# Two layers of graph attention on one core: the shift of layer one from 512 rows, its chunk 0 in f32, layer two's tables built chunk by chunk

**Profiler page.** One profiled execution on the slowest core, in us unless ns is written; L12 is line 12 of the kernel. 1 busy time (PEld: TensorE's weight loads), 2 busy tenths in 40 slices (PEclk: granted clock), 3 DMA queues, 4 the chain that ended last, 5 costly groups with the idle time before them and its releaser, 6 DMA issues.

```text
span 754.5 us, 17078 instructions
## 1 busy us (share of the span) xinstructions
PE 692.8 (92%) x6961; PEld 558.3 (74%) x6961; DVE 653.5 (87%) x1047; ACT 585.8 (78%) x750; POOL 124.0 (16%) x90
## 2 busy tenths in 40 slices
PE   0678999999999999999999999639999999999995
PEld 0246787787787787777877777527888888888884
DVE  5689989989989979989989898679998898898893
ACT  3976878888888888888888888557896797797771
POOL 1121313421322312323213220000000000000000
PEclk9999999999999999999999999959999999999998
DMA  8195757767777767767777765425576766866810
GB/s 251 52 312 187 236 183 237 236 226 230 252 234 232 239 220 251 249 214 248 234 231 252 233 216 120 106 98 113 113 181 136 184 153 145 184 148 147 182 40 17
DMA packets 205858, 141.88 MB, mean 188 GB/s; under 512 B 135088, under 2 KB 172240, under 8 KB 205648
## 3 DMA queue, kind: packets, MB, share of 16 engines
q1 hardware_dynamic: 205136, 138.64, 62.9%
q0 software_dynamic: 640, 2.10, 0.8%
HBM read 71.50 MB, written 35.67 MB: 142 GB/s over the span
## 4 chain that ended last, share of the span: by engine, by line
PE 82%; DVE 9%; ACT 4%; issue 3%; DMA 1%; SPq 0%; POOLq 0%; POOL 0%; DVEq 0%; ACTq 0%
PE zp L538 13%; PE accs L540 13%; PE accs L463 8%; PE zp L439 7%; PE zp L435 7%; PE zp L436 7%; PE zp L437 7%; PE accs L466 6%; PE accs L465 6%; PE accs L468 5%; ACT hold L627 2%; DVE split L1030 1%; DVE mask L1029 1%; PE accs L493 1%; DVE split L895 1%
## 5 line engine op out<-in xcount | busy, mean ns | idle before, releaser
L538 PE MATMUL zp<-hold,mask 128*128 128x258 f16 x1024 | 228.1, 275 | 11.5 <-DVE split L1030 10.2
L540 PE MATMUL accs<-hold,split 128*128 128x258 f16 x1024 | 228.0, 274 | 0.0
L650 ACT ACTIVATE steep<-zp,shift,scale 128x1024 f32<-128x1024 f32 x128 | 154.0, 1203 | 72.5 <-PE zp L439 71.0
L392 POOL TENSOR_SCALAR mask<-adj_in 128x1024 bf16<-128x1024 int32 x64 | 115.3, 1802 | 333.2 <-PE zp L439 172.0
L731 ACT ACTIVATE steep<-hT,t_col 128x512 bf16<-128x512 f32 x256 | 160.8, 710 | 4.7 <-DVE split L1030 4.7
L651 ACT ACTIVATE gentle<-zp,shift,slope 128x1024 f32<-128x1024 f32 x128 | 153.2, 1197 | 0.0
L886 DVE TENSOR_TENSOR prob<-steep,gentle 128x1024 f32<-128x1024 f32 x96 | 117.9, 1228 | 34.6 <-ACT gentle L651 32.9
L465 PE MATMUL accs<-hold,split 128*128 128x129 f16 x768 | 137.7, 220 | 5.9 <-DVE split L895 5.8
L466 PE MATMUL accs<-hold,split 128*128 128x128 f16 x768 | 137.9, 223 | 0.0
L468 PE MATMUL accs<-hold,split 128*128 128x129 f16 x768 | 137.5, 219 | 0.0
L439 PEld LDWEIGHTS zp<-far,mask 128*128 128x128 bf16 x1024 | 79.3, 98 | 61.5 <-issue 1.9
(11 more groups left out here) (149 smaller groups left out, 801.0 us busy)
## 6 DMA issues: line engine op xcount, KB each, us to landing
adj_in<-in_adj_dram SPq DMA_DIRECT2D x64, 1024.0 KB, 6.5
mask_kept<-mask SPq DMA_DIRECT2D x64, 512.0 KB, 3.2
xs<-in_x_dram SPq DMA_DIRECT2D x4, 512.0 KB, 7.8
out_dram<-u POOLq DMA_DIRECT2D x8, 256.0 KB, 3.3
hT<-s_kept SPq DMA_DIRECT2D x1, 1792.0 KB, 6.3
adj_in<-mask_kept SPq DMA_TRANSPOSE x32, 6.4
w0all<-in_L_gnn_W_dram SPq DMA_DIRECT2D x1, 256.0 KB, 4.3
a1b<-in_L_gnn_a_dram SPq DMA_DIRECT2D x1, 128.0 KB, 6.9
```

Source lines behind the costliest of these rows:

```text
L538: nc.tensor.matmul(U[j][:, 0:HT], over[:, r, blk], tables[:, 0, t, :], start=(t == 0), stop=(t == T - 1), skip_group_check=True)
L540: mm = nc.tensor.matmul(V[j][:, 0:HT], under[:, r, blk], tables[:, 1, t, :], start=(t == 0), stop=(t == T - 1), skip_group_check=True)
L650: nc.scalar.activation(steep[:, r, :], zp[r][:, :], ACT.Exp, bias=shift[:, 8:9], scale=scale0[:, 0:1])
```

**Old kernel.**

| what | value |
|---|---|
| median of 3 runs | 755.94 us |
| profiled execution: its own time, its span | 756.18 us, 754.5 us |
| PE busy | 692.8 us (92%) |
| DVE busy | 653.5 us (87%) |
| ACT busy | 585.8 us (78%) |
| POOL busy | 124.0 us (16%) |
| chain that ended last: PE, DVE, ACT | 82%, 9%, 4% |

**Computes.**

```python
def L0(hidden, adj, W, b):                       # hidden (4096, 128), adj (4096, 4096) of 0 and 1
    hw = hidden[None, :, :] * W[:, None, :]
    e = leaky_relu(einsum('knd,md->knm', hw, hidden) + b[:, None, None], 0.2)
    alpha = where(adj == 1, e[0], -9e15)         # and e[1], e[2], e[3] where adj is 2, 3, 4
    return softmax(alpha, axis=-1) @ hidden

def L1(input, adj, W, a):
    h = input @ W                                # (4096, 128)
    e = (h @ a[:128, 0])[:, None] + (h @ a[128:, 0])[None, :]
    e = where(adj > 0, where(e > 0, e, 0.2 * e), -9e15)
    return elu(softmax(e, axis=1) @ h)

h = maximum(layernorm(x), 0);  x = x + L0(h, adj, W0, b0)
h = maximum(layernorm(x), 0);  x = x + L1(h, adj, W1, a1)
```

**Modification.**

- The shift of layer one's exponent is taken from the largest squared norm of the first 512 rows times 1.15, in place of the largest of all rows times 1.01. Row denominators are checked afterwards.
- The preparation (statistics, h, turning, splitting) is done by groups of 512 rows; only the first two stand before the first pairs, the others run between the pairs of chunk 0. The reciprocal root of the variance is a power on GpSimd. In chunk 0 every pair stays f32, and VectorE converts the even half of its masks in place of ScalarE.
- The sum of h comes from `accum_out` of the turning copies; the 64 matmuls of `sum_h` go. The sum for layer two comes the same way, and the 32 matmuls of `totals` go.
- hW is scaled by the rows' rstd before it is projected. The maximum of t is taken from chunk 0's rows, and the tables are built chunk by chunk, two chunks behind layer one's mixing: products on GpSimd, high part on ScalarE, low part on VectorE. The last two chunks' tables, and the last chunk's closing and projection, are done within layer two's first chunk. s is stored chunk by chunk and loaded as a row for each chunk.
- The first chunk of layer two sums its high and low parts into the same 129 columns (two matmuls of 129 columns in place of one of 258), packed two row blocks to a bank; in the other chunks the first round does all of one side, then all of the other.

```diff
...
 TOP0 = 15 * math.log(2.0)
-SPAN0 = 13.0
-TOP1 = 11 * math.log(2.0)
+GUESS0 = 1.15
...
         def is_whole(p):
-            return p % WHOLE == WHOLE - 1
+            return p < K or p % WHOLE == WHOLE - 1
...
+            def load_s(c):
+                sp.wait_ge(s_stored, 16 * (c + 1))
+                if c < 2:
+                    sp.wait_ge(top_made, 1)
+                else:
+                    sp.wait_ge(relued, K * (c - 1))
+                sp.dma_start(s_b[:, c % 2, :],
+                             s_kept.rearrange("t p -> (t p)").rearrange("(a n) -> a n", a=1)[:, cols(c, CW)].to_broadcast([P, CW])
...
                 if b + ADJ_RING < BLOCKS:
                     load_adj(b + ADJ_RING)
-            for g in range(ADJ_RING):
-                load_maskT(g)
-            sp.wait_ge(s_rows_kept, 1)
-            sp.dma_start(s_kept, s_rows[:, :]).then_inc(s_stored, 16)
-            sp.wait_ge(s_stored, 16)
-            sp.dma_start(s_b[:, CW:N], s_kept.rearrange("t p -> (t p)").rearrange("(a n) -> a n", a=1)[:, CW:N].to_broadcast([P, N - CW])
-                         ).then_inc(s_landed, 16)
+                else:
+                    load_maskT(b - (BLOCKS - ADJ_RING))
+            store_s(C - 2)
             for g in range(ADJ_RING, C * K // 4):
+                if g == 6:
+                    store_s(C - 1)
+                if g % 4 == 0 and g >= 8:
+                    load_s(g // 4)
                 load_maskT(g)
...
+            def make_rstd(n):
+                own = pool_own
+                of = rstd if n < GROUPS else rstd1
+                tiles = slots(n % GROUPS)
+                pool.wait_ge(stats_made, n + 1)
+                nc.gpsimd.tensor_scalar(vare[:, tiles], mv[:, tiles, 1], EPS, None, ALU.add).then_inc(own, 1)
+                pool.wait_ge(own, n + 1)
+                nc.gpsimd.tensor_tensor(of[:, tiles], vare[:, tiles], minus_half[:, :], ALU.pow).then_inc(rstd_made, 1)
+                pool.wait_ge(rstd_made, n + 1)
...
+            def fill(c, i):
+                pool.wait_ge(e_made, c + 1)
+                wait(pool, table_lo, 2 * (c - 1) + i + 1)
+                nc.gpsimd.tensor_tensor(full[:, i, :, :], hWx[:, :, 2:D + 3],
+                                        k_col[i][:, slots(c)].unsqueeze(2).to_broadcast([P, CB, TC]), ALU.mult).then_inc(table_full, 1)
...
+                if c == 0 and k in (5, 7, 9, 11):
+                    make_rstd(4 + (k - 5) // 2)
                 convert(p)
+                if c and k == 11:
+                    make_rstd(GROUPS + c - 1)
+                if c >= 2 and k == FILL_AFTER:
+                    for i in range(2):
+                        fill(c - 2, i)
+            for i in range(2):
+                fill(C - 2, i)
+            make_rstd(GROUPS + C - 1)
+            for i in range(2):
+                fill(C - 1, i)
...
+            def early_sums():
+                pe.wait_ge(hT_low, GROUPS)
                 pe.wait_ge(w1_squared, 1)
-                nc.tensor.matmul(V[3][:, 0:P], ones[:, :], wide[:, :], start=True, stop=True).then_inc(w1_normed, 1)
+                nc.tensor.matmul(turned_to(1)[:, 0:P], ones[:, :], wide[:, :], start=True, stop=True).then_inc(w1_normed, 1)
+                pe.wait_ge(h_totaled, 1)
+                nc.tensor.matmul(turned_to(0)[:, 0:P], h_total[:, 0:1].to_broadcast([P, P]), ident[:, :],
+                                 start=True, stop=True).then_inc(h_spread, 1)
...
-            def sum_h():
-                pe.wait_ge(h_split, GROUPS)
-                for t in range(T):
-                    nc.tensor.matmul(accs[1][:, 0:TC], ones_h[:, :], hcat[:, t, 0:TC],
-                                     start=(t == 0), stop=False, skip_group_check=True)
-                    mm = nc.tensor.matmul(accs[1][:, 0:D], ones_h[:, :], hcat[:, t, TC:TC + D],
-                                          start=False, stop=(t == T - 1), skip_group_check=True)
-                mm.then_inc(h_summed, 1)
-
...
             for p in range(PAIRS + LAG):
                 if p < PAIRS:
                     logits(p)
                 if p >= LAG:
                     mix(p - LAG)
-                if p == LAG:
-                    norm_w1()
-                if p - LAG == SUM_H:
-                    sum_h()
+                if p == 0:
+                    turn_h(1)
+                if p % 2 and p // 2 + 2 < GROUPS:
+                    turn_h(p // 2 + 2)
+                if p == EARLY_SUMS:
+                    early_sums()
...
-            turn_u(C - 1)
-            project(C - 1)
-            pe.wait_ge(t_diag, 1)
-            nc.tensor.matmul(accs[0][:, 0:2 * P], ones[:, :], diag_t, start=True, stop=True).then_inc(t_spread, 1)
-            pe.wait_ge(s_diag, 1)
-            nc.tensor.transpose(zp[1][0:T, 0:P], s_col[:, :], ident[:, :]).then_inc(s_turned, 1)
-            nc.tensor.matmul(accs[0][:, CW:PW], ones[:, :], diag_s, start=True, stop=True).then_inc(s_spread, 1)
+
+            def mix1_first(c, q):
+                for k in range(q, q + ROUND):
+                    r = (c * K + k) % SIDE_RING
+                    for i in range(2):
+                        t = 2 * k + i
+                        for j in range(CB):
+                            blk = slice(i * CW + j * P, i * CW + (j + 1) * P)
+                            for to, sides, of in ((zp[0], over[:, r, blk], 0), (zp[1], under[:, under_slot(c * K + k), blk], 1)):
+                                dst = packed(to, j)
+                                nc.tensor.matmul(dst, sides, tables[:, of, t, 0:TC], start=(t == 0 and j % 2 == 0), stop=False,
+                                                 skip_group_check=True)
+                                mm = nc.tensor.matmul(dst, sides, tables[:, of, t, TC:HT], start=False, stop=(t == T - 1),
+                                                      skip_group_check=True)
+                mm.then_inc(mixed1, CB)
...
-            def totals():
-                for t in range(T):
-                    nc.tensor.matmul(V[3][:, SIDE], rstd[:, t:t + 1].to_broadcast([P, P]), hWx[:, t, 2:D + 2],
-                                     start=False, stop=(t == T - 1), skip_group_check=True)
+            def late_sums():
+                pe.wait_ge(h1_totaled, 1)
+                pe.wait_ge(hW_kept, 2 * (C - 1))
+                nc.tensor.matmul(accs[0][:, 0:D], h1_total[:, 0:1].to_broadcast([P, P]), w1x[:, 2:D + 2],
+                                 start=True, stop=True).then_inc(h1_spread, 1)
...
+            pe.wait_ge(exped, PAIRS)
             for c in range(C):
                 for q in range(0, K, ROUND):
-                    mix1(c, q)
-                    if c == 0 and q == TOTALS_AT * ROUND:
-                        totals()
+                    pe.wait_ge(sided, 2 * (c * K + q + ROUND))
+                    if c == 0:
+                        pe.wait_ge(table_lo, 2 * (q // 2 + 1))
+                        mix1_first(c, q)
+                        if q == LAST_TURN_U:
+                            turn_u(C - 1)
+                        if q == LAST_PROJECT:
+                            project(C - 1)
+                        if q == LATE_SUMS:
+                            late_sums()
+                    elif q == 0:
+                        mix1_opening(c, q)
+                    else:
+                        mix1(c, q)
...
+                nc.scalar.activation(hT_hi[:, cols(g, CW)], turned_to(g), ACT.Copy, accum_out=h_part[:, g:g + 1]).then_inc(hT_high, 1)
+
+            def square():
+                act.wait_ge(hT_high, 1)
+                nc.scalar.activation(squares, hT_hi[:, 0:CW], ACT.Square, scale=w0root[:, 1:2]).then_inc(squared, 1)
...
+            def scale_rows(c):
+                act.wait_ge(hW_kept, 2 * (c + 1))
+                act.wait_ge(top_made, 1)
+                nc.scalar.activation(k_col[0][:, slots(c)], hWx[:, :, 1], ACT.Exp, bias=shift[:, 2:3])
+                nc.scalar.activation(k_col[1][:, slots(c)], hWx[:, :, 1], ACT.Exp, bias=shift[:, 3:4], scale=SLOPE).then_inc(e_made, 1)
+
+            def table_high(c, i):
+                if c == 0:
+                    act.wait_ge(mixed, CB * K)
+                    act.wait_ge(h_split, GROUPS)
+                act.wait_ge(table_full, 2 * c + i + 1)
...
+                if p == 0:
+                    keep_turned(1)
+                    make_h(2)
+                if p % 2 and p // 2 + 2 < GROUPS:
+                    keep_turned(p // 2 + 2)
+                    if p // 2 + 3 < GROUPS:
+                        make_h(p // 2 + 3)
...
+                if c >= 2:
+                    if k == KEEP_HW:
+                        keep_hW(c - 2)
+                    if k == SCALE_ROWS:
+                        scale_rows(c - 2)
+                    if k in TABLE_HIGH:
+                        table_high(c - 2, k - TABLE_HIGH[0])
...
+                    if c == 0:
+                        if q == 1:
+                            keep_hW(C - 2)
```

(123 more changed lines are left out.)

711 lines of the change are left out of this document (355 added, 356 removed).

**Effect.** Slower: a run takes 0.88% more time than it did.

| | before | after |
|---|---|---|
| median | 755.33 us (754.23 to 757.03, 13 runs) | 761.88 us (758.39 to 765.26, 13 runs) |
| ratio after / before | | 1.0088 (95% interval 1.0069 to 1.0107) |
| profiled execution, span | 754.5 us | 759.5 us |
| PE busy | 692.8 us | 688.5 us |
| DVE busy | 653.5 us | 631.8 us |

A forecast was written before the change was run, and what follows sets the result against it. TensorE was taken to set the pace in both layers, except at the start and between the layers. From 756 us, 16 us and 26 us were taken off, giving 714 us, between 703 and 728.

The forecast's parts named there:

- the start: Before layer one's first logits: one row group suffices, so they start near 16 us, not 39.4; some 16 us saved net.
- the passage between the layers: Between layers one and two: tables built earlier and last chunk closed beside layer two's first save 26 of 34 us.
- The extra copies in layer one's other chunks: Layer one after its first chunk: about 1 us on VectorE, 1.5 us on ScalarE per chunk, hidden behind nearly full TensorE.
- The small transfers: Layer one's other seven chunks: with products and copies, might stretch each by over 6 us; no separate size given.
- The way to the slower side: Products, copies and small transfers stretch each of seven other chunks by over 6 us, about 760 us; slower: chance 0.03.
- Chunk 0: Layer one's first chunk: about 60 us before, 66 to 70 us after the change.
- f32 pairs: Layer one's first chunk: twelve more pairs in f32, 2.0 us each against 1.35 in f16 parts, add 8 us.
- turnings: Layer one's first chunk: turning the row groups now lies between its pairs and adds about 7 us.
- dropped sums: Layer one's first chunk: the 64 sums of h no longer made give back 3.6 us.

**Why the prediction was wrong.**

The kernel became 0.9% slower (761.9 us against 755.3) where 714 us was forecast. By the spans of the profiled executions, the start and the first two chunks gained 23.3 us and the passage between the layers with what follows 16.0 us, and six chunks between them lost 44.2 us.

The main cause of the measured outcome lies in chunks 2 to 7 of layer one, which took 363.1 us in place of 318.9, and it has two parts. The larger is the store of s and t, 2 KB each in 512 pieces of 4 bytes, issued 0.45 us ahead of a 512 KB store of masks and a 1 MB load of adjacency: with the same bytes in pieces of 16 the kernel took 732.0 us in place of 761.9 (s then lies in memory in another order, so this output is not the reference's; the work is the same). Behind the 4-byte pieces the mask's store took some 10 us in place of 1.8 us (18 us in chunk 2), and the engines stopped meanwhile. The smaller is the pair of products that GpSimd makes for each chunk beside VectorE: with these on VectorE alone it took 742.4 us. With both it took 715.4 us.

- **The extra copies in layer one's other chunks were to hide, since TensorE is near full.** This step failed. It priced the new work by its length on each engine (1 to 1.5 us per chunk) and put it at nothing. Neither of the two costs is of that kind. VectorE's busy time fell, from 653.5 to 631.8 us, and yet TensorE waited for it, because GpSimd's products come in one burst in which a cast on VectorE takes 1.53 us in place of 0.68 and a split 2.06 in place of 1.21. A burst of some 4 us was enough to empty TensorE's supply, and the clock then fell to 0.50 as well.
- **The small transfers had no term in the sum.** They were named only as a way to the slower side, without a price. Their price hangs on their place. One such store in each of six chunks of the kernel before cost 7 us when the mask's store was issued 6.2 us behind it, and 24 us (780.0 us against 756.2) when it was issued 0.4 us behind; a wait of the queue ahead of the store, tried at the same short distance, gave the same 24 us and so adds nothing seen. In the changed kernel, with the store moved so that the mask's store follows 4.1 us behind, the kernel took 739.2 us. On the DMA engines the longer distance is far smaller, since the small pieces wait there behind a load: some 1 us of pause ahead of the mask's store, in place of 0.2 us, brought that store from some 10 us to some 6. How long a pause would make it free was not tried. When the distance is short, transfers run at 3 to 16 GB/s for some 6 us and TensorE and ScalarE stop in the midst of work whose data are there: in the changed kernel TensorE for 8.8 us between two matmuls of one pair, ScalarE for 11.7 us. In chunk 2 the granted clock fell to 0.50 behind that idle time.
- **What the engines lack in those stops is not shown.** The profile names no releaser. A lack of instructions, which come by DMA as well, is one guess: the packets of instructions, which came every 9 to 12 us on one of two queues shortly before, stop in the changed kernel between 146.9 and 173.1 us on both. But TensorE moves again at 167.4 us and ScalarE at 169.5 us, ahead of the next packet, so the profile speaks against it. No run here tested it.
- **The round trip of t** through memory in chunk 2 (stored, and read back as a row for its maximum) was not seen as a stop of the whole queue. It took 20 us there, against 5 us with 16-byte pieces; chunk 2 alone took 69.2 us against 56.4.
- **The way to the slower side** was named: products, copies and small transfers stretch the other seven chunks by over 6 us each, about 760 us. The number came, with 7.4 us in each of six chunks on average, but only in its smaller part by the reason given, that VectorE has little slack. It was given a chance of 0.03.
- **The start** was right in mechanism: the logits were to start near 16 us and did at 18.25 us. Chunk 0 was to grow by 6 to 10 us, though the terms given for it (8 for f32 pairs, 7 for turnings, less 3.6 for dropped sums) add to 11.4. It shrank by 3.1 us (from 61.4 to 58.3). One mis-sized term was the turnings, set at 1 us per group, which took 0.44 us. And TensorE's own idle time within the chunk was not counted: it was 6.8 us before and 2.4 us after. The clock averaged 0.97 in it before and 1.00 after. What share the f32 pairs have in this was not tried. So the start with chunk 0 gave 24.4 us where 16 were forecast.
- **The passage between the layers** was to give 26 us and gave 16.0 us as built, with both costs removed 23.6 us. The forecast was about right for a kernel in which the queue and VectorE are in order. The 6 us that the 16-byte pieces gave back here are measured; the products on VectorE alone gave back 1.8 us; what holds the remaining 2 to 3 us was not tried.

With both costs removed the kernel took 715.4 us, beside a forecast of 714. That closeness is luck: the start with chunk 0 gave 8.6 us more than forecast, the passage 2.4 us less, and chunks 1 to 7 still cost 5.6 us where nothing was forecast. What was missing was the cost of the change inside the stage it was not aimed at.

The Trainium skill, page "GPSIMD Engine Reference", section Specifications, says that GpSimd's SBUF interfaces are shared with VectorE, with contention for VectorE instructions that have two SBUF inputs or a 2-port mode. The trace agrees in kind: the split of two SBUF inputs went from 1.21 to 2.06 us. The page gives no size. The Trainium skill, page "DMA: Bandwidth & Descriptors", section Specifications, gives 512 bytes as the least size of a transfer for line rate. Both layouts tried here have pieces under that, and between them lies a factor that the section does not give: in chunk 2 the store of t landed in 4.3 us in 16-byte pieces and in 20 us in 4-byte pieces.

**What to carry to other kernels.**

Before adding a small transfer to a queue that carries a stream, ask in how many pieces it goes out, and what the queue issues next. Lay the source out so that each partition gives one contiguous piece (the values then lie in memory in another order, and the reader of them has to allow for it, which was not built here). Where that can't be had, put it where nothing large follows directly: with 6.2 us between the issues the price fell from 24 us to 7 for six stores, and not to nothing. Work moved to GpSimd is not free for VectorE: here two products of 0.68 us per chunk were cheaper on VectorE itself (742.4 us) than some 4 us of them on GpSimd beside it (761.9 us).

**What the runs showed of the hardware.**

- A store of 2 KB in 512 pieces of 4 bytes, with a 512 KB store of 1,024-byte pieces right behind it, made that second store take 9.3 to 10.6 us in place of 1.8, with memory at 3 to 16 GB/s for some 6 us of it; two small stores in a row made it 18 us. The small pieces themselves were through some 0.4 us after the first of them. In 128 pieces of 16 bytes the same 2 KB left the second store at 1.9 to 2.6 us, and landed in 1.4 us at the median.
- While that store crawls, engines stop without a wait of the program (TensorE 8.8 us, ScalarE 11.7 us). Where it took only 5.4 to 6.4 us, the profile showed no such stop of ScalarE.
- Beside each other VectorE and GpSimd both have slow instructions. VectorE's cast took 0.68 to 1.53 us. GpSimd's product of 128x516 took between 1.05 and 2.02 us. Its mask conversion took 1.04 us at the least, and with both costs removed one took 8.15 us, while VectorE ran without a pause; that VectorE is the cause of this length is not shown:

```profile
281.18 8.15 POOL L460 TENSOR_SCALAR mask<-adj_in 128x1024 bf16<-128x1024 int32 x1 [4.08 <-DMA adj_in<-in_adj_dram]
```

Even that did not slow the chunk: it took 54.6 us, like its neighbours.
